# Splitting the causal masking of four score banks three to one between ScalarE and VectorE

## The diff under test

A constant `BY_DVE = 1` gives the number of banks that VectorE masks; it was 2. ScalarE takes banks 1, 2 and 3, and TensorE writes the mask values to those three.

```diff
+BY_DVE = 1
             def masks(u):                       # ScalarE
...
-                A(sm[:, 2:4, :, :, :].rearrange("p g q s l -> p (g q s l)"), sc_all[:, 2:4, :].rearrange("p g n -> p (g n)"),
+                A(sm[:, BY_DVE:4, :, :, :].rearrange("p g q s l -> p (g q s l)"), sc_all[:, BY_DVE:4, :].rearrange("p g n -> p (g n)"),
                   ACT.Relu).then_inc(sm1_ready, 1)
...
             def masks(u):                       # VectorE
...
-                V.tensor_tensor(sm[:, 0:2, :, :, :].rearrange("p g q s l -> p (g q s) l"),
-                                sc_all[:, 0:2, :].rearrange("p g (a l) -> p (g a) l", l=P),
-                                causal[:, None, :].broadcast_to([P, 8, P]), ALU.mult).then_inc(sm0_ready, 1)
+                V.tensor_tensor(sm[:, 0:BY_DVE, :, :, :].rearrange("p g q s l -> p (g q s) l"),
+                                sc_all[:, 0:BY_DVE, :].rearrange("p g (a l) -> p (g a) l", l=P),
+                                causal[:, None, :].broadcast_to([P, 4 * BY_DVE, P]), ALU.mult).then_inc(sm0_ready, 1)
...
             def scores(u):                      # TensorE
...
-                for g in (2, 3):
+                for g in range(BY_DVE, 4):
                     M(bank[g].rearrange("p (a l) -> p a l", l=P), ident_bf[:], masked[:, None, :].broadcast_to([P, 4, P]),
                       start=True, stop=False)
...
-                                qk[rows_g, u % 2, 1, s * P:(s + 1) * P], qz[rows_g, s, :, :], start=(g < 2),
-                                stop=(g < 2 or s == U - 1))
+                                qk[rows_g, u % 2, 1, s * P:(s + 1) * P], qz[rows_g, s, :, :], start=(g < BY_DVE),
+                                stop=(g < BY_DVE or s == U - 1))
```

## What the kernel has to compute

```python
h = emb[x] ...                          # (32, 128, 128)
q, k, v = split(layernorm(h) @ W_qkv + b_qkv)          # 8 heads of 16
q = (elu(q) + 1) / sqrt(16);  k = elu(k) + 1
k_d = k * lam ** (-idx);      q_d = q * lam ** idx
num = einsum('blhe,blhef->blhf', q_d, cumsum(einsum('blhe,blhf->blhef', k_d, v)))
den = einsum('blhe,blhe->blh', q_d, cumsum(k_d)) + 1e-06
h = h + layernorm((num / den) @ W_out + b_out) * ln_g + ln_b
h = h + moe(layernorm(h))               # 32 experts, top 2
```

## Baseline

| | |
|---|---|
| Time, median of 3 runs | 307.53 us (306.7 to 308.03) |
| Profiled execution: its own time / its span | 308.75 us / 307.0 us |
| Granted TensorE clock, mean | 0.993 |
| TensorE busy in the span | 282.3 us (92%) |
| VectorE busy | 268.5 us (87%) |
| ScalarE busy | 216.6 us (71%) |
| GpSimd busy | 201.4 us (66%) |

### Its profile

How to read it: one execution, slowest core, us unless ns; L and a number is a source line. 1 busy time by engine, 2 the same in 40 slices (tenths; PEclk the granted TensorE clock), 3 DMA queues, 4 the chain that set the end, 5 groups by cost and what they waited for, 6 DMA issues and landing times.

```text
span 307.0 us, 9856 instructions
## 1 busy us (share of the span) xinstructions
PE 282.3 (92%) x2925; PEld 231.9 (76%) x2925; DVE 268.5 (87%) x946; ACT 216.6 (71%) x674; POOL 201.4 (66%) x230
## 2 busy tenths in 40 slices
PE   2779999999999999969879999999999999999873
PEld 2356776666666677635679999999999999999821
DVE  7688999999999999995779999988988888999771
ACT  2547888888888887543556887887888788788701
POOL 6877777555555556667747666766757877667640
PEclk9999999999999999997999999999999999999999
DMA  3576766566565311223763532223333233320797
GB/s 88 187 288 223 223 218 200 187 196 213 197 220 197 111 58 58 62 62 97 232 220 82 127 101 75 66 66 87 101 81 85 68 94 91 90 71 7 234 357 232
DMA packets 33924, 43.38 MB, mean 141 GB/s; under 512 B 6546, under 2 KB 27299, under 8 KB 31953
## 3 DMA queue, kind: packets, MB, share of 16 engines
q1 hardware_dynamic: 23552, 14.25, 17.4%
q10 hardware_dynamic: 4032, 15.73, 14.9%
q0 software_dynamic: 6288, 12.78, 13.0%
HBM read 27.87 MB, written 14.78 MB: 139 GB/s over the span
## 4 chain that ended last, share of the span: by engine, by line
PE 49%; DVE 26%; issue 10%; DMA 5%; SPq 4%; POOL 3%; ACT 1%; DVEq 1%; ACTq 0%; POOLq 0%
PE bank L1499 9%; PE sc_all L1479 9%; PE sc_all L1483 9%; DVE work L890 4%; DVE st L847 3%; POOL expert_rows L537 3%; DMA wgu_sb<-expert_rows 3%; SPq L419 2%; PE bank L1463 2%; PE sc_all L1265 2%; DVE work L861 2%; PE bank L1313 2%; PE sc_all L1519 2%; DVE aog L910 2%; PE sc_all L1246 2%
## 5 line engine op out<-in xcount | busy, mean ns | idle before, releaser
L537 POOL DMA_INDIRECT expert_rows<-work x95 | 96.8, 1019 | 43.9 <-issue 30.0
L496 POOL DMA_INDIRECT dispatched_rows<-rr,slot x64 | 63.9, 998 | 39.2 <-DVE slot L996 22.2
L1193 DVE SCALAR_TENSOR_TENSOR work<-sc_all,wcur,work 128x128 f32<-128x128 f32 x190 | 57.9, 346 | 14.8 <-PE sc_all L1483 9.6
L729 ACT ACTIVATE work<-sc_all,wcur 128x128 f32<-128x128 f32 x190 | 59.3, 363 | 3.7 <-PE sc_all L1479 1.6
L1499 PE MATMUL bank<-wd_sb,work 128*128 x380 | 58.6, 277 | 2.7 <-DVE work L1193 2.6
L1479 PE MATMUL sc_all<-work,wcur 128*128 128x128 f32 x380 | 58.1, 276 | 0.8 <-DVE wcur L1130 0.8
L1483 PE MATMUL sc_all<-work,wcur 128*128 128x128 f32 x380 | 58.0, 275 | 0.0
L736 ACT ACTIVATE work<-bank,work 128x128 f32<-128x128 f32 x95 | 34.9, 367 | 29.8 <-PE bank L1499 29.8
L1499 PEld LDWEIGHTS bank<-wd_sb,work 128*128 128x128 f32 x380 | 50.1, 192 | 3.9 <-issue 3.8
L1479 PEld LDWEIGHTS sc_all<-work,wcur 128*128 128x128 f32 x380 | 50.0, 192 | 1.1 <-ACT work L723 1.0
L1130 DVE COPY wcur<-wgu_sb 128x516 f32 x95 | 49.1, 517 | 1.2 <-issue 0.7
(11 more groups left out here) (208 smaller groups left out, 509.4 us busy)
## 6 DMA issues: line engine op xcount, KB each, us to landing
wgu_sb<-wgu ACTq DMA_DIRECT2D x8, 1032.0 KB
work<-dispatched_rows SPq DMA_DIRECT2D x95, 65.0 KB
wd_sb<-wd ACTq DMA_DIRECT2D x4, 1024.0 KB
wgu_sb<-expert_rows SPq DMA_DIRECT2D x16, 256.0 KB
rr<-rr SPq DMA_DIRECT2D x16, 128.0 KB, 2.9
bd_sb<-bd ACTq DMA_DIRECT2D x2, 1024.0 KB
expert_rows<-work POOLq DMA_INDIRECT x95, 2.3
out<-wgu_sb SPq DMA_DIRECT2D x5, 256.0 KB, 5.5
```

Of the source, the lines that this page charges most:

```text
L496: pool.indirect_dma_start(xs_dram, bass.IndirectOffsetOnAxis(ap=slot[:, u % BUFS, k, s:s + 1], axis=0), rr[:, u % BUFS, k, s, :], None).th ...
L537: pool.indirect_dma_start(y_dram, bass.IndirectOffsetOnAxis(ap=xs[:, r, D + 1:D + 2].bitcast(U32), axis=0), ysb[:, j % Y, :], None, bounds ...
L729: nc.scalar.activation(sg[:, r, q * P:(q + 1) * P], g_ps[r][:, q * P:(q + 1) * P], ACT.Silu, bias=wcur[:, j % WB, 2 * FF + q:2 * FF + q + ...
L1193: V.scalar_tensor_tensor(out=hh[:, r, q * P:(q + 1) * P], in0=u_ps[r][:, q * P:(q + 1) * P], scalar=wcur[:, j % WB, 2 * FF + 2 + q:2 * FF ...
```

## Measured

New time over old: 1.006, so slower.

| | before | after |
|---|---|---|
| Time, median (7 runs each) | 307.53 us (306.61 to 308.62) | 308.82 us (308.17 to 310.61) |
| After over before, 95% interval | | 1.006 (1.0033 to 1.0087) |
| Profiled execution: own time / span | 308.75 / 307.0 us | 310.61 / 308.0 us |
| TensorE / VectorE / ScalarE busy | 282.3 / 268.5 / 216.6 us | 284.6 / 261.2 / 221.4 us |

The change made the kernel slower by 0.6%. VectorE lost 7.3 us of work in the whole span, ScalarE gained 4.8 us and TensorE 2.3 us.

The account below looks back on a forecast made before the run. VectorE bounded the middle attention units and TensorE those around them, the limit then passing to TensorE; about 1.4 us gained and 1.4 us lost sum near zero, with a tenth or two left: 307.4 us, range 305.8 to 309.3 us.

Parts of the forecast that it names:

- slower case: Attention: ScalarE's longer copy delays VectorE's inputs; eight units stay at 7.50 us, total 308.9 us; over 0.5% slower: chance 0.22.
- VectorE is the limit in the middle, TensorE in the fill and the tail.: Attention stage: VectorE sets 7.50 us a unit from about 40 to 106 us, TensorE 7.10 us in units around that.
- VectorE's masking loses 0.57 us, TensorE gets 0.23 us.: Each attention unit: VectorE's 1.14 us of masking is halved; one more mask matmul adds about 0.23 us to TensorE.
- ScalarE's copy grows but delays nothing, since `attend` (the matmuls that read the masked scores) starts well after it.: Attention unit: copy grows from 1.00 to at most 1.50 us, ending by 106.41 us; its reading matmuls start at 107.23 us.
- The limit then passes to TensorE at 7.33 us a unit, a gain of 1.4 us over eight or nine.: Middle attention units: 7.50 us falls to TensorE's 7.33 us, 0.17 us each, about 1.4 us over eight or nine.
- the 7.10 us that the sum began with: TensorE-limited attention units: the output projection recurs after 7.10 us; adding 0.23 us gives TensorE's 7.33 us a unit.
- Six units pay 0.23 us, 1.4 us in all.: Six attention units already limited by TensorE, before and behind the middle: each 0.23 us longer, about 1.4 us lost.
- VectorE's relief while the pipeline fills may leave a tenth or two.: Attention pipeline's fill: less VectorE masking may leave a gain of a tenth or two of a microsecond.
- The expert stage is untouched.: Expert stage: the change acts in the attention stage alone, so no time changes here.

## Review

### Why the prediction was wrong, and why its slower case came

The prediction was 307.4 us, with a chance of 0.63 for a difference within 0.5%; the kernel took 308.82 us, 0.6% more than before. That lies in the range of 305.8 to 309.3 us, and close to the 308.9 us of its slower case, in which VectorE waits for what stands behind ScalarE's longer copy and gains nothing; slower by over 0.5% had been given 0.22. The attention stage is told here in four phases: the opening, from ScalarE's first mask copy to the first output projection; the fill, the three units after that; the middle, the next nine; and the tail, the last three.

That the number of the slower case came so near is in part luck. The slower case had the middle units gain nothing, and no loss but TensorE's. Measured, the middle gained 0.69 us, and ScalarE's longer copy took nearly as much again outside it, 0.43 us in the opening and 0.15 us in the tail beyond what the third mask matmul alone costs there.

The main cause of the outcome: adding the mask values to a third bank costs TensorE about 0.21 us in the opening and in each of the three units behind it and 0.40 us over the last three, and the relief of VectorE, which should have paid for it, is mostly lost because ScalarE's longer copy closes a new round of waits. Of the 2.48 us that the nine middle units give when that round is opened (67.48 to 65.00 us), the change got 0.69 us. The third mask matmul alone made the kernel slower by 0.45% (0.19 to 0.71%) and its attention phases longer by 1.30 us. The shift of one bank from VectorE to ScalarE alone, with that bank left unmasked, made no measurable difference (0.9995, 0.9975 to 1.0015), and its phases were 0.26 us longer. Both together, which is the change, gave +1.14 us in the attention phases.

- *VectorE is the limit in the middle, TensorE in the fill and the tail.* Right. With the third matmul alone the nine middle units took 67.52 us against 67.48 us, and the three of the fill 20.62 us against 19.97 us.
- *VectorE's masking loses 0.57 us, TensorE gets 0.23 us.* About right: 1.22 to 0.69 us is 0.53 us, and the matmul costs 0.21 us.
- *ScalarE's copy grows but delays nothing, since `attend` (the matmuls that read the masked scores) starts well after it.* This is the step that failed, and at two places. In the first unit nothing hides the copy: `attend` waits for its end, and starts 1.52 us after its start in place of 1.10 us, so 0.42 us are lost. In the middle `attend` indeed does not wait, but what ScalarE does next does: the inverse deviation of the third norm comes 0.43 us later, VectorE waits 0.36 us for it in each unit, its scaled output comes later, and TensorE's transposes wait for that. The look went to the consumer of the copy and not to the next instruction of the same engine. The slower case named this mechanism, but priced it as the loss of the whole gain of the middle.
- *The limit then passes to TensorE at 7.33 us a unit, a gain of 1.4 us over eight or nine.* The new limit was the round ScalarE, VectorE, TensorE, ScalarE at 7.42 us, and the middle gained 0.69 us. Two runs show it. Without the third matmul the middle units still took about 7.43 us, so TensorE's work did not set them. With the deviation computed ahead of the copy, and nothing else altered in the changed kernel, they took 7.22 us, and the kernel took 305.70 us, ratio 0.9956 (0.9928 to 0.9985) to the one before. The same exchange in the kernel before gave 1.0015 (0.9988 to 1.0041), so it is no gain of its own. TensorE's true round was thus 7.22 us: the 7.10 us that the sum began with was read in the tail, where a unit is a little longer than TensorE's own 7.01 us (37.56 to 44.57 us in the fill).
- *Six units pay 0.23 us, 1.4 us in all.* Near: the third matmul alone cost 0.21 us in the opening, 0.65 us in the fill and 0.40 us in the tail, 1.26 us.
- *VectorE's relief while the pipeline fills may leave a tenth or two.* Wrong in sign: with the copies three to one alone, the opening lost 0.43 us, as ScalarE's copy ended last there, and the fill stayed at 19.97 us.
- *The expert stage is untouched.* Right as far as the two profiles go: 173.41 us against 173.56 us from the last projection to the end.

The sum of the attention phases, +0.64 +0.64 -0.69 +0.55 = +1.14 us, meets the 1.3 us between the medians. A second comparison of the two kernels, beside other runs, gave 1.0086 (1.0052 to 1.0120), some 1.6 to 3.7 us, with the same phases, so there something is added that the phases do not hold. About 0.6 us of it lies outside the span: the execution's own time less its span was 1.73 us on average in the kernel before and 2.31 us in the changed one. The granted clock points to another part: over the 14 runs of the changed kernel its mean was 0.992 and 0.993 in the two sets, over the 47 of the kernel before in the later sets 0.997. Of these 47, the 29 with 0.998 or more had a span of 304.9 us on average and the other 18 one of 305.8 us; of the 14 only one had 0.998 or more. The windows show the loss between the last projection and the expert tiles. Kernel after, then the kernel with the change in units 5 to 13 (columns: stretch, length, busy us and count of TensorE, its weight loads, VectorE, ScalarE, GpSimd, granted clock, DMA share, GB/s):

```profile
135.00:140.00 5.00, 3.05 (x24) 1.78 (x24) 4.34 (x24) 2.23 (x8) 3.62 (x5) 0.88 0.20 62
140.00:145.00 5.00, 4.96 (x32) 2.53 (x32) 2.53 (x18) 1.60 (x5) 3.85 (x4) 0.78 0.27 84
```

```profile
135.00:140.00 5.00, 3.00 (x25) 1.71 (x25) 4.48 (x30) 2.41 (x8) 3.86 (x5) 1.00 0.26 80
140.00:145.00 5.00, 4.96 (x51) 2.66 (x50) 3.24 (x22) 2.20 (x6) 3.78 (x5) 1.00 0.31 93
```

A mean of 0.78 is a mix of the two levels, 1.2 and 2.4 GHz. The kernel before has 0.87 and 0.79 in the same two stretches of its own profile, so between the profiles of the kernels before and after the clock explains no difference. Whether the change makes the loss more frequent, and by what, stays open. The third mask matmul does not bring it in every order: with it alone the mean over the executions was 0.993, with it and the deviation ahead of the copy 0.997, with the copies alone 0.996.

Two statements of the Trainium skill bear on this. "ScalarE: Activation LUTs", section "Step-by-step: what each stage is for", gives ScalarE 0.833 ns an element whatever the function; the trace agrees, as 512 more elements took 1434 - 1006 = 428 ns, 0.84 ns each. "Perfetto Trace Analysis", section "Optimizing Scalar/DVE Operations", says that an engine which is not saturated but causes bubbles on others may be helped by breaking up its instructions. ScalarE was such an engine: in the changed kernel it was busy 72% of the span and yet held VectorE up for 0.36 us a unit. The copy was not broken up here; putting the short operation ahead of it had the effect.

### What to carry to other kernels

When work moves to an engine with idle time, follow not only the consumer of the moved work but also the next instructions in that engine's order, and who waits for them: 0.43 us more in one ScalarE copy took 1.79 us of a gain of 2.48 us in the middle units, though ScalarE was far from full, and one exchange in its order gave it back. Price a cost that hits every unit by phase: it is free where another engine is the limit, and full where its own engine is, so a pipeline with a short middle can lose on a change that helps the middle. Read an engine's own period where the chain is that engine alone, and in more than one place. A chain that names one engine alone can still hold a wait for another: the changed kernel's did, until a short operation was moved.

### What was unexpected of the hardware

The start-up before the first unit differed between executions by 0.35 to 0.6 us with no difference in the kernel's code there: ScalarE's first mask copy started at 19.75 us in the kernel before, and at 20.30 us in the one that is identical to it up to unit 4. In the latter the first matmuls that project to queries and keys took longer (a pair of them 1.02 us against 0.60 us). So starts were compared from the first mask copy on, and not from the beginning of the span.
